# Attention unit of a residual graph network: inverse rows and projection ahead of the scores, normalisation ahead of mask 6, first reciprocal one tile earlier

**Profile.** One profiled execution on the slowest core, in us unless ns is written; L12 is line 12 of the kernel. 1 busy time (PEld: TensorE's weight loads), 2 busy tenths in 40 slices (PEclk: granted clock), 3 DMA queues, 4 the chain that ended last, 5 costly groups with the idle time before them and its releaser, 6 DMA issues.

```text
span 2128.3 us, 40492 instructions
## 1 busy us (share of the span) xinstructions
PE 1853.9 (87%) x10439; PEld 985.8 (46%) x10446; DVE 1567.0 (74%) x2831; ACT 1499.5 (70%) x2262; POOL 1416.8 (67%) x964
## 2 busy tenths in 40 slices
PE   7787666289999999999999999999999999999994
PEld 5443222144554554554455455455445445554542
DVE  3558997777777776777777677777767767776776
ACT  3214444278877887887788788878878878887883
POOL 0117997247776776877677677767767776776672
PEclk9989998589999999999999999999999999999997
DMA  8000000045544544544454454544544454454453
GB/s 208 30 0 1 0 0 1 10 80 98 99 83 83 111 80 80 108 88 93 88 95 89 83 104 84 102 85 84 99 83 93 92 106 80 87 110 79 82 90 69
DMA packets 635430, 166.97 MB, mean 78 GB/s; under 512 B 631920, under 2 KB 633200, under 8 KB 635376
## 3 DMA queue, kind: packets, MB, share of 16 engines
q1 hardware_dynamic: 629824, 165.10, 40.7%
q10 hardware_dynamic: 5552, 1.20, 0.4%
HBM read 13.13 MB, written 2.10 MB: 7 GB/s over the span
## 4 chain that ended last, share of the span: by engine, by line
PE 64%; DVE 12%; issue 9%; ACT 6%; POOL 4%; SPq 1%; DMA 1%; DVEq 1%; ACTq 0%; POOLq 0%
PE ps L827 18%; PE ps L840 12%; PE ps L857 12%; PE ps L862 6%; ACT probs L454 5%; DVE masked L1369 4%; PE ps L879 4%; PE ps L898 3%; PE ps L639 2%; POOL adjT L1573 2%; DVE y_lo L1413 2%; DVE y_hi L1411 2%; POOL tmp_d L1569 2%; PE ps L869 2%; PE ps L887 1%
## 5 line engine op out<-in xcount | busy, mean ns | idle before, releaser
L1369 DVE CUSTOM_DVE_ANT_0 masked<-ps,adj_mask,cur_scale 128x1024 f32<-128x1024 f32 x576 | 736.2, 1278 | 249.1 <-PE ps L827 200.5
L1618 POOL TENSOR_TENSOR d_lo<-probs,d_hi 128x1024 f16<-128x1024 f32 x288 | 615.2, 2136 | 93.0 <-ACT d_hi L463 93.0
L1610 POOL TENSOR_SCALAR zm<-zc 128x512 f32<-128x512 f32 x142 | 272.4, 1918 | 353.6 <-ACT zc L491 302.8
L454 ACT ACTIVATE probs<-masked,shift 128x1024 f32<-128x1024 f32 x288 | 328.6, 1141 | 44.2 <-DVE inverse L1386 41.3
L827 PE MATMUL ps<-ax,y_hi 128*128 (+1 forms) x1152 | 348.6, 384 | 1.1 <-ACT ax L545 1.1
L827 PE MATMUL ps<-ax,y_lo 128*128 (+1 forms) x1152 | 345.4, 382 | 0.0
L454 ACT ACTIVATE probs<-masked,neg_max 128x1024 f32<-128x1024 f32 x288 | 329.4, 1144 | 1.2 <-DVE neg_max L1369 1.0
L840 PE MATMUL ps<-ident,probs 128*128 128x128 f32 x2304 | 304.4, 275 | 19.3 <-DVE ax L1420 14.9
L463 ACT ACTIVATE d_hi<-probs 128x1024 f16<-128x1024 f32 x288 | 304.0, 1055 | 20.2
L840 PEld LDWEIGHTS ps<-ident,probs 128*128 128x128 f32 x2304 | 264.3, 142 | 96.7 <-issue 36.9
L862 PE MATMUL ps<-pt,xs 128*64 128x256 f32 x2304 | 279.4, 384 | 33.6 <-DVE osum L1394 33.6
(11 more groups left out here) (258 smaller groups left out, 2409.4 us busy)
## 6 DMA issues: line engine op xcount, KB each, us to landing
pt_hi<-d_hi SPq DMA_TRANSPOSE x288, 3.3
pt_lo<-d_lo SPq DMA_TRANSPOSE x288, 3.3
adjT<-in_adjT SPq DMA_DIRECT2D x8, 512.0 KB, 6.6
tmp_d<-in_adj SPq DMA_DIRECT2D x8, 512.0 KB, 4.0
x_nat<-in_x SPq DMA_DIRECT2D x8, 256.0 KB, 7.9
out<-x SPq DMA_DIRECT2D x4, 512.0 KB, 4.5
mask_t<-in_HT SPq DMA_DIRECT2D x2, 256.0 KB, 4.4
w_all<-in_WhT ACTq DMA_DIRECT2D x2, 256.0 KB, 6.4
```

The costliest lines, as they stand in the source:

```text
L454: act.activation(probs[:, t % 4, :], masked[:, t % 2, :], ACT.Exp, scale=-1.0, bias=(shift if t < BY_DMA else neg_max)[:, t % 2:t % 2 + 1] ...
L1369: nc.vector.tensor_tensor_reduce(out=masked[:, t % 2, :], in0=ps[:, 2 * (t % 2):2 * (t % 2) + 2, :].rearrange("p a b -> p (a b)"), in1=adj ...
L1610: g.tensor_scalar(zm[:], zc[:, cc, :], 0.0, -0.99, ALU.min, ALU.mult).then_inc(s("zm"), 1)
L1618: g.tensor_tensor(d_lo[:, t, :], probs[:, t, :], d_hi[:, t, :], ALU.subtract).then_inc(s("d_lo"), 1)
```

**Old kernel.**

| | before |
|---|---|
| median of 3 runs | 2128.02 us (2127.76 to 2128.44) |
| profiled execution, its own time | 2130.18 us |
| its span | 2128.3 us |
| PE (TensorE matmul) busy | 1853.9 us, 87% |
| DVE (VectorE) busy | 1567.0 us, 74% |
| ACT (ScalarE) busy | 1499.5 us, 70% |
| POOL (GpSimd) busy | 1416.8 us, 67% |
| ACT idle ahead of exp (L454), put down to the reciprocal (L1386) | 41.3 us in all |
| chain that ended last, share of PE | 64% |
| chain, share of DVE / issue / ACT | 12% / 9% / 6% |

**Task.**

```python
def gat_layer(x, graph, W, b):
    h = x @ W
    s = jnp.einsum('bnd,bmd->bnm', h, h) * graph
    s = jnp.where(s == 0.0, NEG_INF, s)
    a = jax.nn.softmax(s, axis=2)
    return jnp.einsum('bnm,bmd->bnd', a, h) + b
heads = jax.vmap(lambda W, b: gat_layer(flow_x, graph, W, b))(Wh, bh)
cat = jnp.moveaxis(heads, 0, 2).reshape(B, N, H * D)
x = jax.nn.leaky_relu(cat, negative_slope=0.01)
out = gat_layer(x, graph, W_out, b_out)
return jax.nn.leaky_relu(out, negative_slope=0.01)
# around it: x = layernorm(x + layer(x)), float32
```

**Modification.** On TensorE `repeat_inverse(v - 1)` with its waits goes from behind turn 4 to ahead of scores 6, and `project(v - 1)` from behind turn 5 to ahead of scores 7. On VectorE `normalise(v - 1)` goes from behind mask 6 and copy 4 to ahead of mask 6, and `invert(v, 0)` from tile 6 to tile 5. On ScalarE `take_proj(v - 1)` goes from ahead of exp 7 to behind exp 6.

```diff
@@ ScalarE, unit
-                    if t == 6 and not first:
-                        take_proj(v - 1, prev_out)
                     if t < 7:
                         exp(v, t + 1)
                     elif not last:
                         exp(v + 1, 0)
+                    if t == 5 and not first:
+                        take_proj(v - 1, prev_out)
                     if t >= BY_DMA:
                         copy(v, t)
@@ TensorE, unit
                 for t in range(T):
+                    if t == 4 and not first:
+                        if last:
+                            pe.wait_ge(s("z"), v)
+                        else:
+                            pe.wait_ge(s("y_out"), 2 * v + 4)
+                        if back is not None:
+                            pe.wait_ge(s("h_x2"), back + 1)
+                        repeat_inverse(v - 1)
+                    if t == 5 and not first:
+                        project(v - 1, prev_out)
                     if t < 6:
                         scores(v, t + 2, o)
...
-                    if t == 4 and not first:
-                        if last:
-                            pe.wait_ge(s("z"), v)
-                        else:
-                            pe.wait_ge(s("y_out"), 2 * v + 4)
-                        if back is not None:
-                            pe.wait_ge(s("h_x2"), back + 1)
-                        repeat_inverse(v - 1)
-                    if t == 5 and not first:
-                        project(v - 1, prev_out)
@@ VectorE, unit
                 for t in range(T):
+                    if t == 4 and not first:
+                        normalise(v - 1)
                     if t == 4 and h_batch is not None:
                         take_h(h_batch, 0)
                         take_h(h_batch, 1)
...
                     if t >= BY_DMA:
                         copy(v, t)
-                    if t == 4 and not first:
-                        normalise(v - 1)
-                    if t == 6:
+                    if t == 5:
                         invert(v, 0)
```

**Outcome.** Change in run time: +3.4%.

| | before | after |
|---|---|---|
| median | 2127.89 us (2127.61 to 2128.44, 4 runs) | 2201.33 us (2198.22 to 2203.64, 4 runs) |
| ratio | | 1.0342, 95% interval 1.0329 to 1.0354 |
| span of the profiled execution | 2128.3 us | 2201.6 us |
| PE / DVE busy | 87% / 74% | 85% / 72% |
| ACT / POOL busy | 70% / 67% | 69% / 64% |

The account below looks back on a forecast made before the run. A two-part ring bounds the unit: ScalarE from low_sum to y_hi with VectorE's y_lo, then gapless TensorE to the next low_sum. 0.45 + 0.35 - 0.15 = 0.65 us per unit, over some 63 units 41 us: 2168 us, range 2143 to 2186.

Parts of the forecast that it names:

- The wait for y_lo, 0.45 us a unit: On TensorE ahead of scores 6: the inverse rows newly wait for y_lo, 0.3 to 0.6 us, taken as 0.45.
- The second wait, ahead of turn 6: On TensorE: mask 7 and copy 5 take 2.2 us against 1.84 of turn 5 and scores 0; about 0.35 more wait.
- Given back, 0.15 us: On TensorE: turn 5's present wait for copy 4, about 0.15 us, is now covered by the projection and scores 7.
- The output attentions as ordinary units: In the kernel sum: 0.65 us per unit over some 63 units, 41 us; no separate term for output attentions.
- The output projections about even: Units with the output projection idle longer before turn 4, so the inverse rows hide there; about even.
- The multiplication ahead of mask 6 hides: On VectorE: the multiplication's 0.68 us delays mask 6, but exp 6 and turn 6 have room.
- The earlier reciprocal pays nothing: On ScalarE: exp 0's wait, 41.3 us or 0.57 a unit, pays nothing, since low_sum waits for TensorE's gapless stretch.
- The forecast's mechanism of turn 6: Projection leaves its place behind turn 5, where its 1.06 us cover mask 7 and copy 5, which turn 6 needs.

**Why the prediction had the direction and two of the waits, but too small a sum.**

The change made the kernel slower by 73.4 us (2127.89 to 2201.33). I forecast 2168 us, +40, with a range of 2143 to 2186, which did not hold the time. In what follows "scores 6" is TensorE's scores of tile 6, "turn 6" its transposes of tile 6, "mask 7" and "copy 5" are VectorE's work on tiles 7 and 5, and scores 0 and 1 are those of the next unit. Times "after low_sum" count from ScalarE's first sum of a unit (L478). A usual unit is one in the middle of a batch: 21.98 us before, 22.96 after.

The main cause: on TensorE the transposes that spread the inverses (the inverse rows) went ahead of scores 6, and with them their wait for y_lo, VectorE's last read of the PSUM bank that they write. TensorE works in the order of its program, so scores 6 and all that hangs on it start 0.98 us later (9.66 instead of 8.68 us after low_sum): 0.50 for the wait and 0.48 for the rows. In their old place the rows had cost nothing, as turn 5 waited there for copy 4 in any case. The waits that follow let none of it be caught up. Moving that block alone gives 2195.23 us and a usual unit of 22.97 us.

Point by point:

- **The wait for y_lo, 0.45 us a unit.** Right: 0.50 (0.41 idle in the trace). With y_lo taken 1.15 us earlier it is gone and the unit is 0.50 us shorter (2165.13 us).
- **The second wait, ahead of turn 6, 0.35 us because the projection no longer covers mask 7 and copy 5.** Right in kind, mis-sized: 0.60, of which 0.55 is waiting and the rest turn 6 itself, 0.93 us instead of 0.87. I had set 2.2 us of VectorE's work against 1.84 of TensorE's from the chain's modelled end of scores 7 (1229.24 in the trace before), while turn 5 is already under way from 1229.07 (the lines below). Start to start it is 0.34 us to mask 7, 1.21 to the copy, 0.69 for it and 0.05 to turn 6, 2.29 us against 1.74. The Trainium skill ("Perfetto Trace Analysis", Tensor Engine Instruction) says that the profiler estimates the end of a matmul rather than observing it. The trace fits that: the next matmul starts 0.17 us ahead of that end.

```profile
1228.64 0.59 PE L827 MATMUL ps<-ax,y_lo 128*128 x2
1229.07 1.04 PE L840 MATMUL ps<-ident,probs 128*128 128x128 f32 x8
```

- **Given back, 0.15 us.** Right: scores 7, ahead of turn 5, takes 0.87 us instead of 0.98, and turn 5 without a wait ahead of it is some 0.06 shorter, 0.17 together. Turn 5 lost another 0.1 by no longer having the projection behind it, but turn 4, which has it now, gained 0.08.
- **Left out: the seams.** Besides that 0.08 the groups of instructions in their new neighbourhood take 0.07 us more a unit, without a wait that the trace shows; why is open. So the usual unit has 0.98 us where I had 0.65, and the 62 intervals between units in the heads give 55.1 us.
- **The output attentions as ordinary units.** This is the step that failed outright. I multiplied by 63 without looking at one, which gave the last nine units 0.65 us each, under 6 us together. They cost 17.5. There the wait for y_lo was present before the change, ahead of the transposes of h (0.94 us before and after). What is new is that the inverse rows wait for ScalarE's copy of that h out of the same bank, 1.16 us; scores 6 starts at 11.21 us instead of 9.43, and the unit grows by 1.78 us. Two of the units grew by 3.4, as the granted clock stood at 0.50 for 3.4 us in each; that is 3.3 of the 17.5 us. With the old order in the last nine units the kernel takes 2184.82 us.
- **The output projections about even.** Nearly: 28.01 to 28.37 us. With the inverse rows moved alone they gain, 27.81, so the rest of the change costs 0.56 there.
- **The multiplication ahead of mask 6 hides.** Right in the usual unit: mask 6 waits for scores 6 in any case (10.87 us after low_sum with and without the multiplication moved).
- **The earlier reciprocal pays nothing, though 41.3 us of ScalarE's idle time were put down to it.** Right: moved alone it gives 2128.97 us, ratio 1.0003. It ended an idle time in front of another, for turn 7, which grew from 0.59 to 1.23 us.

The forecast's mechanism of turn 6 needs one addition. Two loops run from TensorE's scores over mask and copy to a turn, one from turn 4 to turn 5 and one from turn 5 to turn 6. Each takes 2.29 us start to start, with only 1.74 us of a turn and scores inside. Before, each had a filler, the inverse rows (0.43) in the first and the projection (1.06) in the second. The change moves the projection into the first and leaves the second empty. Moving only the inverse rows leaves the first empty and costs the same. With the projection behind scores 7, where it lies in both, the unit is 0.35 us shorter (2173.30 us), not 0.55: turn 5, copy 5 alone and turn 6 are a shorter loop of 1.95 us. With that and the earlier y_lo together the kernel takes 2139.05 us, ratio 1.0047, and TensorE has no wait left ahead of the inverse rows.

Both waits repeat in every usual unit and both are for a read of a PSUM bank, the one of y and that of the turned tile. The Trainium skill ("Perfetto Trace Analysis", Identifying Performance Opportunities) says that such consistent bubbles can mean that SBUF or PSUM has no room for the next tile. The runs agree for the bank of y in so far as freeing it earlier removes the wait of 0.43 us. Whether more banks would help was not tried; the kernel's one PSUM tensor has eight and it uses them all.

**What to carry to other kernels.**

When work is moved ahead in an in-order queue, cost its waits as waits of all that stands behind it, and list for each loop to another engine and back what filled it before and what fills it now; a moved block can leave one loop open even where it closes another. Sum start to start, not from modelled ends. And look at one unit of every kind, the rare ones too: nine of 72 units brought about a fifth of this loss by their order alone (14.2 us).

**What the runs showed of the hardware.**

The usual units of one trace repeat to about 0.01 us, so a change of 0.1 us per unit can be read directly from one trace. From the start of a turn (eight fp32 transposes, 0.87 us to the next instruction) VectorE's copy started 1.20 us later, and from the start of scores (0.87 us) a mask 1.21 us later (8.68 to 9.89): VectorE starts about 0.33 us past the start of TensorE's next group. The other way, TensorE's turn started 0.05 us behind the end of VectorE's copy, and the inverse rows 0.13 us behind the end of y_lo. An eight-transpose turn behind a wait takes 0.93 us instead of 0.87 to the next instruction, and behind the projection it takes 0.93 without a wait too.

The granted clock of TensorE stayed at 1.00, its upper level of 2.4 GHz, in the changed kernel from 1269 to 1292 us, with two idle times of 0.4 us in it. In two output units it fell to 0.50, the lower level of 1.2 GHz, for 3.4 us: once about 0.5 us after TensorE had started again behind its wait of 1.16 us, with 4.45 of the last 7.00 us busy, and it rose after TensorE had been busy for all of the 3.40 us. Two matmuls of scores took 1.01 us in that stretch instead of 0.59, and the unit 1.67 us more.
